# One graph layer with attention and a two-choice mixture of experts on one core: merged router matmuls, new orders of a hand-scheduled loop, 71 blocks a pass, and beta 3 added by VectorE

## The chip, the cores and the metric

The kernel runs on one NeuronCore of one Trainium2 chip. TensorE multiplies, VectorE and ScalarE work element by element, GpSimd does some element work and issues the indirect DMAs, and SyncE issues all other DMAs. The metric is the time of one execution on the device in microseconds (us), as the median of several runs. Lower is better.

## The reference

The input x has 128 graphs of 128 nodes with 256 features, and one adjacency matrix `adj` (128 x 128) serves all graphs. What is computed, cut down:

```python
n = layernorm(x)
lam = eigvalsh(adj)[-1] + 1e-8
h  = layernorm((2*adj/lam - I) @ n @ Wc + bc) * g1 + be1
x1 = relu(h) + n
q, k, v = x1 @ Wq, x1 @ Wk, x1 @ Wv                 # 4 heads of 64
o  = softmax(mask(q @ k.T / 8, adj > 0)) @ v @ Wo + bo
x2 = layernorm(x1 + o) * g2 + be2
m  = gelu(x2 @ W1 + b1) @ W2 + b2                   # hidden size 512
x  = x + (layernorm(x2 + m) * g3 + be3)
t  = layernorm(x)                                   # 16384 tokens
rw, re = top_k(softmax(t @ router_w.T), 2)          # 8 experts
out = x + t + sum over the 2 choices: rw * (gelu(t @ w1[e] + b1[e]) @ w2[e] + b2[e])
```

## The kernel before

**Two stages.** The first stage does everything up to the choice of experts. It takes 4 graphs (512 tokens) as a group, so there are 32 groups (`NG`). At its end each token's row (normalised values, weight, mean, standard deviation, where to go next) is scattered by indirect DMA into a DRAM table sorted by expert, once for each choice (`slots`). The second stage goes over that table in blocks of 256 rows, one pass for each choice, `NBLK = TOK // BLK + E` = 72 blocks a pass, 144 in all. A block is loaded, turned by TensorE (L2055), multiplied by the first weights (L2069, 12 matmuls) and by the second (L2087, 12 matmuls), and scattered into a partial sum or the output. A block number past the last real one works on a dummy region. The tables of up to 8 experts can fill at most (16384 + 8 x 255) // 256 = 71 blocks.

**The pipeline of the first stage.** `pipeline` runs the same body, a tick, on every engine. In tick u the code handles group u in its first part (`m0`), group u-1 in `m1`, and so on up to `m7` and, for a wait, `m9`. Ticks 0 to 9 are written out (the head, `fill`), ticks 10 to 31 are a loop, ticks 32 to 38 are written out (the drain). The order of the parts within a tick is written by hand for each engine, and it is what decides who waits for whom. TensorE's order in the loop is: second half of the attention values of m3 (`mix_values`, L1946), scores of m2 (L1931), second MLP matmul of m6 (`project` with `w_f2`, L1893), output projection of m3 (L1893), first half of the first MLP matmul of m5 (L1903), `logits` of m7 (L1956), its second half, `mix_graph` of m0 (L1884), values of m2 (L1918), turned probabilities of m2 (L1937), graph layer weights of m0 (L1918), first attention values, second turned probabilities, `ranks` of m7 (L1964, L1968), then q and k of m1 (L1903). Four PSUM tensors of two banks, D0 to D3, are handed round between them.

**The work around it.** `logits` makes 6 matmuls of 8 columns for each of 4 graphs (three products of high and low half-precision parts over 2 chunks), 24 in all. `ranks` counts, by 14 matmuls of 16 columns, how many tokens before each one chose the same expert. VectorE scales the logits (`lg`, L1417), finds the top values (L1052, L1057), builds `oneh` (L1062) and `picked` (L1068), and adds the running `count`. GpSimd multiplies the attention probabilities by `rinv` in two halves (`normalise`, L563), adds `be3` to the residual `x_res` (L581, in the drain L601), and issues 8 indirect DMAs for each group (`scatter`, L569). `rinv` comes from VectorE at L1407 and L1428. SyncE issues the loads of x, of `x_res` and of the expert weights in pieces (`expert_piece`), and three DMA transposes for each tick: `x1s` (L459), `x2s` (L462) and `tT` (L465), each behind the VectorE operation that writes the low part (`x1r`, `x2r`, `tr`). Only VectorE and the drains of ScalarE and GpSimd have orders of their own outside the loop; TensorE and SyncE use the loop's order everywhere, and so does VectorE's head apart from its waits.

The lines quoted most:

```python
def scatter(g, j):                       # GpSimd, 2 indirect DMAs
if m5.active(NG):                        # GpSimd, L581
    pool.wait_ge(xres_loaded, m5.n(1, 16))
    pool.tensor_tensor(x_res, x_res, rows[:, BE3], ALU.add).then_inc(xres_ready, 1)
```

Of the kernel before, what the change touches and what calls it, by code (L numbers as in the profile page):

```python
# [91 lines left out]
def two_passes(eng, count, depth, tick, step):  # L92

    assert count % step == 0 and depth <= step
    for k in range(2):
        for u in range(k * count, k * count + step):
            tick(Group(eng, u), None)
        with eng.Fori(k * count + step, (k + 1) * count - 1, step) as i:
            cache = {}
            for u in range(step):  # L100
                tick(Group(eng, u, i, cache), k)
    for u in range(2 * count, 2 * count + depth - 1):
        tick(Group(eng, u), None)


def build_program(nc, x, adj, Wc, bc, g1, be1, Wq, Wk, Wv, Wo, bo, g2, be2, W1, b1, W2, b2, g3, be3,
# [20 lines left out]
    NBLK = TOK // BLK + E  # L127
# [9 lines left out]
    with ctx:  # L137
# [23 lines left out]
        w_rs = sb("w_rs", [P, 2, KC, E], F16)  # L161
# [63 lines left out]
        picked = sb("picked", [P, T, 2, E], F16)  # L225
# [33 lines left out]
        assert NBLK == (E + 1) * NROW  # L259
# [28 lines left out]
        piece_loaded = sem("piece_loaded")  # L288
        piece_lo = sem("piece_lo")
# [14 lines left out]
        stats_step = [sem(f"stats_step{i}") for i in range(5)]  # L304
        whitened = {i: sem(f"whitened{i}") for i in (1, 2, 3,)}
        scaled = {i: sem(f"scaled{i}") for i in (3,)}
# [21 lines left out]
        q_ready = sem("q_ready")  # L328
        k_done = sem("k_done")
        k_ready = sem("k_ready")  # L330
        v_done = sem("v_done")
        sc_done = [sem(f"sc_done{i}") for i in range(2)]
# [5 lines left out]
        pv_done = {i: sem(f"pv_done{i}") for i in (1,)}  # L338
        oT_ready = {i: sem(f"oT_ready{i}") for i in (1,)}
# [11 lines left out]
        xres_ready = sem("xres_ready")  # L351
# [17 lines left out]
        weight_step = sem("weight_step")  # L369
        mt_loaded = [sem(f"mt_loaded{i}") for i in range(NROW)]  # L370
# [19 lines left out]
        def split_jobs():  # L390
# [5 lines left out]
            jobs.append((None, [P, KC, E], w_rs[:, 0], w_rs[:, 1]))  # L396
# [15 lines left out]
        def _(sp):  # L412
# [37 lines left out]
            def tick(u):  # L450
                m0, m1, m2, m3, m5, m6, m7 = (u.back(k) for k in (0, 1, 2, 3, 5, 6, 7))
                if m0.active(NG, 1):
                    row = m0.n(0, T)
                    sp.dma_start(x_in[:, m0.par()], x_v[:, ds(row, T), :]).then_inc(x_loaded[m0.par()], 16)
                if m2.active(NG):
                    own_wait(sp, const_ready, (x1lo_ready, m2.n(1)))
# [3 lines left out]
                if m5.active(NG):  # L460
                    own_wait(sp, const_ready, (x2lo_ready, m5.n(1)))
                    sp.dma_start_transpose(turned(x2s), in_line(x2r)).then_inc(x2_turned, 16)  # L462
# [3 lines left out]
                if m0.active(NG):  # L466
                    at = piece_rows(m0)
                    if m1.active(NG):
                        sp.wait_ge(piece_lo, m1.n(1))
                    expert_piece(m0, at)  # L470
                if m6.active(NG):
                    row = m6.n(0, T)
                    sp.dma_start(x_res[:, :, :], x_v[:, ds(row, T), :]).then_inc(xres_loaded, 16)
# [5 lines left out]
            pipeline(sp, NG, 8, tick, 10)  # L479
# [13 lines left out]
            def moe_tick(u, k):  # L493
                b = u
                if b.active(2 * NBLK):
# [3 lines left out]
                    if b.has(NROW):  # L499
                        sp.wait_ge(y_ready, b.n(1 - NROW))  # L500
# [7 lines left out]
                if b.active(2 * NBLK) and (k == 1 or b.off >= NBLK):  # L508
                    if b.reg is None and b.off == NBLK:

                        for i in range(NY):
                            sp.wait_ge(y_scattered[i], 16 * TB * NBLK // NY)
# [15 lines left out]
        def _(pool):  # L528
# [5 lines left out]
            pool.memset(before_h[:, :], 1.0)  # L534
            pool.memset(ident[:, :], 0.0)
# [38 lines left out]
            def tick(u):  # L574
                m0, m1, m5, m6, m7 = (u.back(k) for k in (0, 1, 5, 6, 7))
                if m1.active(NG):
                    pool.wait_ge(rinv_ready[1], m1.n(1))
                    normalise(1).then_inc(prob_ready[1], 1)
                if m5.active(NG):
                    pool.wait_ge(xres_loaded, m5.n(1, 16))  # L580
                    pool.tensor_tensor(x_res[:, :, :], x_res[:, :, :], rows[:, BE3].unsqueeze(1).to_broadcast([P, T, D]), ALU.add).then_inc(xres_ready, 1)  # L581
                if m7.active(NG):
                    scatter(m7, 3)
                if m6.active(NG):
                    own_wait(pool, const_ready, (slot_ready, m6.n(1)))
                    scatter(m6, 0)
                    scatter(m6, 1)
                if m0.active(NG):
                    pool.wait_ge(rinv_ready[0], m0.n(1))
                    normalise(0).then_inc(prob_ready[0], 1)  # L590
                if m6.active(NG):
                    scatter(m6, 2)

            def drain_tick(u):
                m1, m5, m6, m7 = (u.back(k) for k in (1, 5, 6, 7))
                if m1.active(NG):
                    pool.wait_ge(rinv_ready[1], m1.n(1))
                    normalise(1).then_inc(prob_ready[1], 1)
                if m5.active(NG):
                    pool.wait_ge(xres_loaded, m5.n(1, 16))  # L600
                    pool.tensor_tensor(x_res[:, :, :], x_res[:, :, :], rows[:, BE3].unsqueeze(1).to_broadcast([P, T, D]), ALU.add).then_inc(xres_ready, 1)  # L601
                if m7.active(NG):
# [1517 lines left out]
```

## Time and profile before

| | before |
|---|---|
| median of 3 runs | 1876.81 us (1874.99 to 1877.84) |
| the profiled execution's own time | 1880.25 us |
| its span, first to last instruction | 1878.5 us |
| mean granted TensorE clock | 0.971 |
| PE busy | 1713.2 us (91%) |
| VectorE (DVE) busy | 1613.5 us (86%) |
| ScalarE (ACT) busy | 1452.0 us (77%) |
| GpSimd (POOL) busy | 824.7 us (44%) |

The span is 1.75 us shorter than the profiled execution's time, and that time is 3.4 us above the median. PE is the matmul part of TensorE. A share of busy time is an average over stages with different limits, so the rows below are taken by stage. Tick 0 begins on TensorE at 43.30 us, tick 10 at 370.14 us, tick 31 at 1156.65 us, and the first block of the second stage at 1368.44 us.

### The profile page before, as it was taken

How to read it: one execution, taken by the hardware profiler on the slowest of the kernel's cores; microseconds unless marked ns; L12 is line 12 of the kernel's file. 1: busy time of each engine (PE TensorE's matmuls, PEld its weight loads, DVE VectorE, ACT ScalarE, POOL GpSimd, SP SyncE). 2: the span in 40 equal slices, each digit the busy share in tenths (PEclk: the TensorE clock that was granted, in tenths of full speed). 3: DMA queues.
4: the chain of work that ended last, by engine and by line, in shares of the span. 5: the costliest groups of instructions: out<-in, count | busy, mean ns of one | idle time of the engine just before them, and what ended most of it. 6: DMA issues, size and time to landing. Idle time of an engine off the chain costs nothing.

```text
span 1878.5 us, 45740 instructions
## 1 busy us (share of the span) xinstructions
PE 1713.2 (91%) x13222; PEld 1316.6 (70%) x13223; DVE 1613.5 (86%) x4932; ACT 1452.0 (77%) x3544; POOL 824.7 (44%) x665
## 2 busy tenths in 40 slices
PE   6498999999999999999999999987089999899996
PEld 4366777777777777777777777664067787778775
DVE  5557799999999999999999999876668888788886
ACT  2468888888988888889888888865178998666664
POOL 0011123444344434443444353445436766566675
PEclk9899999999999999999999999998589999999998
DMA  5122244444444444445434543334545555477774
GB/s 131 48 48 52 65 85 112 109 102 109 111 105 102 107 119 103 97 109 122 100 97 107 126 102 81 94 87 119 141 144 178 175 168 164 150 228 234 229 233 124
DMA packets 349755, 231.01 MB, mean 123 GB/s; under 512 B 221291, under 2 KB 332909, under 8 KB 349552
## 3 DMA queue, kind: packets, MB, share of 16 engines
q1 hardware_dynamic: 323568, 162.54, 36.2%
q0 software_dynamic: 26112, 67.55, 10.3%
q8 instruction: 37, 0.61, 0.1%
q14 instruction: 38, 0.31, 0.1%
HBM read 99.49 MB, written 84.38 MB: 98 GB/s over the span
## 4 chain that ended last, share of the span: by engine, by line
PE 57%; DVE 27%; issue 8%; ACT 5%; DMA 2%; POOL 1%; SPq 1%; DVEq 0%; ACTq 0%; POOLq 0%
PE D L1893 11%; PE D L2087 11%; PE D L2069 10%; PE D L1903 10%; DVE st L923 6%; DVE oneh L1062 3%; PE D L2055 3%; PE D L1931 3%; PE D L1946 3%; DVE shifts L1413 2%; PE D L1918 2%; DVE xps L1047 2%; DMA tT<-tr 1%; DVE hb L1392 1%; DVE mv L929 1%
## 5 line engine op out<-in xcount | busy, mean ns | idle before, releaser
L563 POOL TENSOR_TENSOR prob<-prob,rinv 128x1024 f32<-128x1024 f32 x64 | 131.4, 2054 | 603.8 <-DVE rinv L1407 295.9
L569 POOL DMA_INDIRECT choice_rows<-row_out,slot_now x256 | 284.0, 1109 | 245.2 <-DVE row_out L1535 127.1
L2087 PE MATMUL D<-m_w,prob 128*128 x1728 | 222.1, 276 | 16.7 <-issue 13.3
L1893 PE MATMUL D<-w_f,hid 128*128 128x256 f32 x1024 | 229.6, 383 | 0.0
L1893 PEld LDWEIGHTS D<-w_f,hid 128*128 128x128 f32 x1024 | 196.9, 192 | 30.4
L2087 PEld LDWEIGHTS D<-m_w,prob 128*128 128x128 f16 x1728 | 157.2, 97 | 75.7 <-issue 48.7
L620 POOL DMA_INDIRECT partial_sums<-x,idx x144 | 163.5, 1136 | 99.6 <-DVE x L1813 60.1
L620 POOL DMA_INDIRECT out_dram<-x,idx x144 | 166.7, 1157 | 81.4 <-DVE x L1813 41.2
L643 ACT ACTIVATE prob<-prob,nmx 128x128 f32<-128x128 f32 x512 | 197.6, 393 | 4.8 <-DVE nmx L1097 4.7
L880 ACT ACTIVATE prob<-D,m_b 128x256 f16<-128x256 f32 x288 | 120.8, 470 | 90.4 <-PE D L2069 90.4
L1903 PE MATMUL D<-x2s,w_f 128*128 128x512 f16 x768 | 179.0, 384 | 4.5 <-DMA x2s<-x2r 3.0
L1903 PE MATMUL D<-x1s,w_qkv 128*128 128x512 f16 x768 | 172.6, 381 | 0.0
L1802 DVE SCALAR_TENSOR_TENSOR x<-D,m_b 128x512 f32<-128x512 f32 x144 | 99.5, 691 | 42.5 <-issue 40.6
L1903 PEld LDWEIGHTS D<-x2s,w_f 128*128 128x128 f16 x768 | 73.2, 98 | 87.8 <-DVE zb L1574 5.2
L1903 PEld LDWEIGHTS D<-x1s,w_qkv 128*128 128x128 f16 x768 | 73.5, 98 | 84.5 <-issue 2.4
L880 ACT ACTIVATE hid<-D,m_b 128x256 f32<-128x256 f32 x288 | 120.9, 479 | 0.0
L1792 DVE TENSOR_TENSOR prob<-hid,prob 128x512 f16<-128x512 f32 x144 | 99.5, 691 | 22.8 <-ACT hid L880 18.7
L1893 PE MATMUL D<-w_o,oT 128*128 128x256 f32 x512 | 115.7, 379 | 0.0
L2069 PE MATMUL D<-x2s,m_w 128*128 128x256 f16 x864 | 107.4, 274 | 5.3 <-DVE x2s L1786 5.3
L2069 PE MATMUL D<-x1s,m_w 128*128 128x256 f16 x864 | 108.9, 276 | 0.1
L1893 PEld LDWEIGHTS D<-w_o,oT 128*128 128x128 f32 x512 | 97.3, 190 | 16.2
L1946 PE MATMUL D<-pT,v 128*64 128x128 f32 x1024 | 101.2, 279 | 3.3 <-ACT pT L821 2.4
(423 smaller groups left out, 4286.3 us busy)
## 6 DMA issues: line engine op xcount, KB each, us to landing
x_in<-in_x_dram SPq DMA_DIRECT2D x32, 512.0 KB, 5.3
x_res<-in_x_dram SPq DMA_DIRECT2D x32, 512.0 KB, 4.8
row_out<-choice_rows SPq DMA_DIRECT2D x36, 260.0 KB, 2.8
row_out<-choice_rows SPq DMA_DIRECT2D x36, 258.0 KB, 2.8
x<-choice_rows SPq DMA_DIRECT2D x18, 260.0 KB
x<-choice_rows SPq DMA_DIRECT2D x18, 258.0 KB
hb<-partial_sums SPq DMA_DIRECT2D x18, 256.0 KB
yb<-partial_sums SPq DMA_DIRECT2D x18, 256.0 KB, 3.7
```

The source lines that it names most:

```text
L563: return pool.tensor_tensor(prob[:, jj], prob[:, jj], rinv[:, jj].unsqueeze(2).to_broadcast([P, 8, P]), ALU.mult)
L569: pool.indirect_dma_start(out=slots[k], in_=row_out[:, g.par(), j, FROM[k]:FROM[k] + WIDTH[k]], in_offset=None, out_offset=bass.IndirectOf ...
L620: pool.indirect_dma_start(out=(partial, out_rows)[part], in_=y_out[b.off % NY][:, j, :], in_offset=None, out_offset=bass.IndirectOffsetOnA ...
L643: last = act.activation(prob[:, jj, i], prob[:, jj, i], ACT.Exp, bias=nmx[:, jj, i:i + 1], scale=float(1 / np.sqrt(HD)), accum_out=rsum[:, ...
L880: last = act.activation(dst[:, m, 0:BLK], D1[:, b.par() * 512 + m * BLK:b.par() * 512 + (m + 1) * BLK], ACT.Gelu, bias=m_b1[:, ds(e * KC + ...
L923: last = dve.bn_stats(st[:, k, j], src[:, j])
L1792: dve.tensor_tensor(hS[:, b.par(), 1], hid[:, 2 * b.par():2 * b.par() + 2, 0:BLK], hS[:, b.par(), 0], ALU.subtract).then_inc(mh_lo, 1)
L1893: last = pe.matmul(bank[:, j * D:(j + 1) * D], lhs[:, c, j * P:(j + 1) * P], w[:, c], start=False, stop=(j % 2 == 1 and c == chunks - 1))
L1903: last = pe.matmul(bank[:, m * GT:(m + 1) * GT], w[:, a, c, col + m * P:col + (m + 1) * P], parts[:, b, c], start=(n == 0), stop=(n == len ...
L1946: last = pe.matmul(bank[r * HD:(r + 1) * HD, col:col + P], v[:, g.par(), 2 * jj + j, h * HD:(h + 1) * HD], pT[:, r * 4 + j * 2 + m], start ...
L2069: last = pe.matmul(D1[:, b.par() * 512 + m * BLK:b.par() * 512 + (m + 1) * BLK], m_w[:, 0, a, ds(e * ES + c * D + m * P, P)], tS[b.par()][ ...
L2087: last = pe.matmul(D2[:, b.par() * 512 + j * D:b.par() * 512 + (j + 1) * D], hS[:, b.par(), p, c, j * P:(j + 1) * P], m_w[:, 1, a, ds(e * ...
```

## The change

**Router matmuls.** `w_rs` is stored so that the high and low parts of the router's weights lie side by side. `logits` then makes one matmul of 16 columns with the high part of the tokens and one of 8 columns with the low part, for each of 2 chunks and 4 graphs: 16 in all. VectorE adds the two sets of columns with one `tensor_reduce`, and the factor 1/64 moves into ScalarE's `exp`. `ranks` runs over all graphs at once: 5 matmuls of 80, 64, 48, 32 and 16 columns.

**Orders.** The loop bodies of all five engines are rewritten in another order, and the PSUM tensors are handed out anew. TensorE's tick now runs: `logits` m7, values m2, first MLP half m5, turned probabilities m2, `mix_graph` m0, second MLP half m5, first attention values m2, `ranks` m7, graph layer weights m0, second turned probabilities m2, q and k m1, second attention values m2, scores m1, second MLP matmul m5, output projection m2. Every engine gets a head of its own (`fill_tick`) and, but for small differences, a drain of its own (`drain_tick`). On GpSimd the 8 scatters of a group stand together ahead of the two `normalise`. On SyncE the order is `x1s`, piece, load of x, `tT`, `x_res`, `x2s`. In ScalarE's head the normalised x of m0 now stands ahead of the first exponentials of m2 (before: behind them).

**Blocks.** `NBLK` is 71 instead of 72, and `two_passes` writes out the first 7 blocks of each pass, where it wrote 8, ahead of a loop over 64.

**Beta 3.** The addition of `be3` to `x_res` moves from GpSimd to VectorE, ahead of the multiplication of `zb` by `g3`.

```diff
-    NBLK = TOK // BLK + E
+    NBLK = (TOK + E * (BLK - 1)) // BLK
@@ logits
-                    for a, b in PARTS:
+                    for b in range(2):
                         for c in range(KC):
-                            last = pe.matmul(bank[:, j * E:(j + 1) * E], t_v[:, b, c, j], w_rs[:, a, c], ...)
+                            last = pe.matmul(bank[:, j * 2 * E:(j * 2 + 2 - b) * E], t_v[:, b, c, j],
+                                             w_rs[:, c, 0:2 - b].rearrange("p a e -> p (a e)"), ...)
@@ ranks
+                F, flags = 2 * E, picked[:, :, :, :].rearrange("p j k e -> p (j k e)")
+                pe.matmul(bank[:, 0:(T + 1) * F], before_h[:, :], flags, start=True, stop=False)
+                for i in range(1, T + 1):
+                    last = pe.matmul(bank[:, i * F:(T + 1) * F], ones_h[:, :], flags[:, 0:(T + 1 - i) * F],
+                                     start=False, stop=(i == T))
@@ VectorE, loop
+                    dve.wait_ge(whitened[2], m4.n(1))
+                    dve.tensor_tensor(x2[:, m4.par(), HALVES[0]], yb[:, HALVES[0]], row(G2), ALU.mult)
+                    dve.reciprocal(rinv[:, 0], rsum[:, 0]).then_inc(rinv_ready[0], 1)
+                    dve.tensor_tensor(x2[:, m4.par(), HALVES[1]], yb[:, HALVES[1]], row(G2), ALU.mult)
+                    dve.tensor_scalar(nmx[:, 1], mx[:, 1], -float(1 / np.sqrt(HD)), None, ALU.mult)
...
+                    dve.reciprocal(rinv[:, 1], rsum[:, 1]).then_inc(rinv_ready[1], 1)
+                    one_hot().then_inc(choice_step, 1)
+                    dve.scalar_tensor_tensor(out=rstd[:, 3], in0=nt[:, 3], scalar=1.5, in1=root0[:, 3], ...)
+                    dve.tensor_tensor(d_top[:, :], top[:, :, 1], top[:, :, 0], ALU.subtract)
...
+                    dve.wait_ge(xres_loaded, m6.n(1, 16))
+                    dve.tensor_tensor(x_res[:, :, :], x_res[:, :, :], row(BE3, ALL), ALU.add)
@@ SyncE, loop
+                    sp.dma_start_transpose(turned(x1s), in_line(x1r)).then_inc(x1_turned, 16)
+                    expert_piece(m2, at)
+                    sp.dma_start(x_in[:, m0.par()], x_v[:, ds(row, T), :]).then_inc(x_loaded[m0.par()], 16)
@@ GpSimd
-                    pool.tensor_tensor(x_res[:, :, :], x_res[:, :, :], rows[:, BE3]..., ALU.add)
```

## Rows read from the trace of the kernel before

**Rows 1.** Busy time by stage: stretch, its length, PE, PEld, DVE, ACT, POOL, clock
```profile
43.30:183.15 139.85, 105.58 (x729) 78.49 (x730) 85.47 (x233) 84.10 (x243) 12.93 (x7) 0.91 0.21 50
...
370.14:1156.65 786.51, 780.77 (x5966) 588.52 (x5964) 762.15 (x2584) 698.82 (x1744) 323.86 (x232) 1.00 0.43 106
...
1256.51:1343.76 87.25, 47.11 (x315) 31.06 (x311) 56.53 (x258) 42.98 (x79) 44.41 (x38) 0.79 0.44 108
```

**Rows 2.** Timeline of TensorE in one tick of the loop: start, us, instruction, idle before
```profile
568.70 0.18 PE L1964 MATMUL D<-picked,before_h 128*128 128x16 f16 x1 [0.27 <-DVE picked L1068]
...
569.07 5.34 PE L1903 MATMUL D<-x1s,w_qkv 128*128 128x512 f16 x24
...
591.66 0.75 PE L1956 MATMUL D<-w_rs,tT 128*128 128x8 f16 x24
592.27 2.75 PE L1903 MATMUL D<-x2s,w_f 128*128 128x512 f16 x12
```

**Rows 3.** Timeline of VectorE in the same tick
```profile
563.28 2.44 DVE L1062 TENSOR_TENSOR oneh<-eighth,topf 128x32 f32<-128x32 f32 x2
565.64 1.21 DVE L1443 TENSOR_TENSOR zb<-zb,rows 128x1024 f32<-128x1024 f32 x1
...
568.38 0.27 DVE L1068 TENSOR_TENSOR picked<-oneh,sign 128x32 f16<-128x32 f32 x2
...
585.39 0.69 DVE L1357 TENSOR_TENSOR zb<-D,x 128x512 f32<-128x512 f32 x1 [0.61 <-PE D L1893]
...
593.07 0.19 DVE L1407 RECIPROCAL rinv<-rsum 128x8 f32<-128x8 f32 x1
593.18 0.64 DVE L1409 SCALAR_TENSOR_TENSOR x<-hb,x 128x512 f32<-128x512 f32 x1
593.74 1.86 DVE L1413 SCALAR_TENSOR_TENSOR shifts<-mv,rstd 128x4 f32<-128x4 f32 x1
595.52 0.18 DVE L1417 TENSOR_SCALAR lg<-D 128x32 f32<-128x32 f32 x1
```

**Rows 4.** Timeline of GpSimd in the same and the next tick
```profile
561.44 1.89 POOL L563 TENSOR_TENSOR prob<-prob,rinv 128x1024 f32<-128x1024 f32 x1 [0.89 <-DVE rinv L1428]
563.30 2.37 POOL L581 TENSOR_TENSOR x_res<-x_res,rows 128x1024 f32<-128x1024 f32 x1
...
593.35 2.22 POOL L563 TENSOR_TENSOR prob<-prob,rinv 128x1024 f32<-128x1024 f32 x1 [13.52 <-DVE rinv L1407]
```

**Rows 5.** The chain that ended last, in the head: start us, us, what
```profile
87.18 3.19 ACT prob L643 x16
90.36 1.98 ACT x L662 x4
...
98.68 0.87 PE D L1937 x8
...
105.14 5.18 PE D L1903 x24
110.33 1.51 PE D L1946 x16
111.84 1.11 PE D L1931 x16
...
116.70 3.19 ACT prob L643 x16
```

**Rows 6.** The same chain in the drain
```profile
1302.93 1.90 DVE topf L1645
...
1315.62 6.71 DMA tT<-tr
```

**Rows 7.** Groups of instructions of the drain: busy us, mean ns
```profile
L1645 DVE CAST topf<-topi 128x8 f32<-128x8 uint32 x7 | 5.6, 797 | 0.1
```

**Rows 8.** Busy time of L2055 alone (4 matmuls a block): stretch, length, PE
```profile
1640.00:1840.00 200.00, 36.00 (x240) 28.14 (x240) 1.00 0.77 230
```

**Rows 9.** DMA issues: times issued, KB each, median us to landing
```profile
x_in<-in_x_dram SPq DMA_DIRECT2D x32, 512.0 KB, 5.3
...
x1s<-x1r SPq DMA_TRANSPOSE x32, 4.3
```

More of the change, by code:

```diff
@@ new lines, in drain_tick @@
+            def drain_tick(u):
+                m2, m3, m5, m6, m7 = (u.back(k) for k in (2, 3, 5, 6, 7))
+                if m2.active(NG):
+                    own_wait(sp, const_ready, (x1lo_ready, m2.n(1)))
+                    sp.dma_start_transpose(turned(x1s), in_line(x1r)).then_inc(x1_turned, 16)
+                if m6.active(NG):
+                    row = m6.n(0, T)
+                    if m7.active(NG):
+                        sp.wait_ge(xn_ready, m7.n(0, 2, 2))
+                    sp.dma_start(x_res[:, :, :], x_v[:, ds(row, T), :]).then_inc(xres_loaded, 16)
+                if m2.active(NG):
+                    at = piece_rows(m2)
+                    if m3.active(NG):
+                        sp.wait_ge(piece_lo, m3.n(1))
+                    expert_piece(m2, at)
+                if m5.active(NG):
+                    own_wait(sp, const_ready, (x2lo_ready, m5.n(1)))
@@ L478, in _ @@
             sp.wait_ge(const_ready, 1)
-            pipeline(sp, NG, 8, tick, 10)
+            pipeline(sp, NG, 8, tick, 10, fill=fill_tick, drain=drain_tick)
             zeroed = NG + NG // 2
@@ L499, in moe_tick @@
                     if b.has(NROW):
-                        sp.wait_ge(y_ready, b.n(1 - NROW))
+                        early = b.reg is not None and k == 0 and b.off < NROW
+                        sp.wait_ge(y_ready, b.n((2 if early else 1) - NROW))
                     row = sp.value_load(blk_row[0:1, ds(b.n(), 1)], min_val=0, max_val=ROWS - BLK)
@@ L572, in scatter, with fill_tick @@
                         .then_inc(scattered[g.par()], 16)
[L574 to L583, printed above, removed]
+            def fill_tick(u):
+                m0, m6 = (u.back(k) for k in (0, 6))
                 if m6.active(NG):
-                    own_wait(pool, const_ready, (slot_ready, m6.n(1)))
+                    own_wait(pool, const_ready, (weights_ready, m6.n(1)))
                     scatter(m6, 0)
                     scatter(m6, 1)
+                    scatter(m6, 2)
+                    scatter(m6, 3)
                 if m0.active(NG):
@@ L1067, in pick @@
                 for k in range(2):
-                    last = dve.tensor_tensor(picked[:, :, k], oneh[:, :, k],
+                    last = dve.tensor_tensor(picked[:, 0:T, k], oneh[:, :, k],
                                              sign[:, :].unsqueeze(1).to_broadcast([P, T, E]), ALU.mult)
```

1653 lines of the change are left out of this document (971 added, 682 removed).

## The prediction

> **What bounds the kernel now.** I read the busy times by stage first. In the loop, ticks 10 to 31, 21 ticks take 786.51 us, 37.45 us each, and TensorE is busy for 780.77 us of it, 37.18 a tick [rows 1]. VectorE is busy for 762.15, 36.29 a tick. So TensorE bounds the loop and VectorE is 0.9 us behind it. The timelines of one tick show that both wait once for the other: TensorE 0.27 us for `picked` ahead of `ranks` [rows 2], VectorE 0.61 us for the MLP's second matmul [rows 3]. The reader is to see a ring in that: VectorE from 585.39 to `picked`, TensorE from `ranks` to the end of L1893, and round again in 37.45. Nothing gets faster unless the ring, VectorE and TensorE all do.
>
> Of VectorE's busy time a part is no work. `shifts` on 4 elements took 1.86 us, and two `oneh` of 32 elements took 2.44 [rows 3], where two like them (`picked`) took 0.27. GpSimd's timeline has the reason: the `normalise` of 593.35 ends at 595.57 and `shifts` at 595.60; the `x_res` add of 563.30 ends at 565.67 and `oneh` at 565.72 [rows 3, 4]. By starts, `shifts` lost 595.52 - 593.74 - 0.08 = 1.70 and `oneh` 565.64 - 563.28 - 0.19 = 2.17. The second `normalise` (561.44) cost VectorE only about 0.1.
>
> The head's first five ticks take 139.85 us with TensorE busy for 105.58 [rows 1]: a chain of waits. From tick 7 on TensorE is full. At the end of the drain, 87.25 us for four ticks have 47.11 of TensorE [rows 1], another chain. The second stage is TensorE's: 4 of its 12 + 12 + 4 matmuls mark a block, and 240 of them in 200 us are 60 blocks, 3.33 us each [rows 8].
>
> **Blocks: -6.7.** One block fewer in each of two passes, both dummies: 2 x 3.33 = 6.7 us on the path that sets the end. Only the first load behind the written-out blocks of pass one waits for a later block, with 7 blocks of cover (23 us for a load of some 3). Bounds: 6 to 8.
>
> **Router matmuls: TensorE -0.41 a tick.** 24 `logits` take 592.27 - 591.66 = 0.61, 25 ns each; 16 take 0.41, saving 0.20. The 14 of `ranks` take 569.07 - 568.70 = 0.37, 26 ns each [rows 2]. Five, some with 80 columns, take between 5 x 26 = 0.13 and, at the pitch of a 512-column matmul scaled to 80 columns or not below it, 0.2; I take 0.16, saving 0.21. TensorE's own need falls from 37.18 less the modelled tail to about 36.6. That helps only if VectorE lets it.
>
> **Beta 3 and the locks: VectorE about +0.7 a tick.** The add on VectorE costs what the 1024-element `zb` product does, 1.21 with an overlap of some 0.08 with its neighbour, so 1.13 [rows 3]; the new reduction of the logits about 0.03 more than the scaling. GpSimd's add goes, and with it 2.17 of stall. But the order decides what stands under the two `normalise`. The first starts right behind `rinv`; one half of `x2` slips in ahead, as L1409 does now, and then comes `nmx` on 8 elements, SBUF to SBUF. I expect it held until 2.46 us after `rinv`, as `shifts` is (595.53 - 593.07) [rows 3], a loss of 1.76. The second is followed by `oneh`, `rstd`, `d_top` and `shifts`, all with two SBUF inputs: a loss of 1.80, where the old order has 0.1, because the low part of `xps` (one PSUM input) and the statistics run under it. So stalls go from 3.97 to 3.56, work up by 1.16. VectorE needs 36.29 - 3.97 + 1.16 + 3.56 = 37.04, plus its small waits on itself, today 37.45 - 36.29 - 0.61 = 0.55: 37.6 a tick. Bounds: with `nmx` not held 35.8, below TensorE's 36.6; with both held and one more late thing, 38.5.
>
> The Trainium skill (SBUF — State Buffer, "Who interferes with whom") says that VectorE and GpSimd share one pair of ports as an exclusive lock, and that an instruction with two SBUF inputs or in a two-port mode contends while one with a single SBUF input outside those modes does not. The trace agrees with the first half, and by it both `nmx` (a two-port mode) and the small two-input operations are held in the new order; were they not, a tick would be TensorE's 36.6.
>
> Everything else in the loop I cost at nothing, with thin cover. The wait for `xps` low: from `zb` to its end 16.8 us of VectorE, stalls included, then 20.3 of TensorE from the graph weights to the end of L1893, 37.1. The transpose of `x1s`: 15.6 + 4.3 [rows 9] + 0.4 + 16.1 = 36.4. ScalarE: from the aggregate of `mv` to the end of the `yb` normalisation about 12.9, against 12.8 on VectorE. None is over 37.6, all are near it. I take 37.6: +0.15 x 22 ticks = **+3.3**.
>
> **Head: -11.** Now one ring of ticks 2 to 4 runs through the first exponentials (3.19), the normalised x (1.98), `mix_graph`, v, the graph weights, q and k, the scores, and back: 116.70 - 87.18 = 29.5 us [rows 5]. In the new head the normalised x stands ahead of the exponentials, so that `mix_graph` doesn't hang on them. The ring is then: first mask and maximum 2.6 (from the end of L1931 at 112.95 to 116.70 is 3.75, less 1.13 for the second mask), exponentials 3.2, `rinv` and `normalise` 2.5, turned probabilities 0.9 and their copies 1.2, second exponentials 3.2, `normalise` 2.3, turned 1.1, q and k 5.2, attention values 1.5, scores 1.1, some 1 of latency: 25.8. That is 3.7 less for each of three ticks, 11. The terms are the rows' durations [rows 3 to 5]; copies and latency are estimates between them. Ticks 5 to 9 are full and follow the loop, which I cost at nothing. Bounds: 0 (the transpose or VectorE's new order takes the chain's place) to 18 (five ticks).
>
> **Drain: -5.** Four ticks between logits take 87.25, 21.8 each [rows 1], in a ring that the transpose of `tT` (6.71) is part of [rows 6]. In it `topf` on 8 elements took 1.90 once, and 0.80 as a mean of seven [rows 6, 7], held by GpSimd's `x_res` add; that is 0.7 of hold, since a free one takes 0.1 as other 8-element operations do. The add now runs on VectorE, mostly under the transpose. 8 fewer logits at the ring's head give 0.2, and weights taken after the additions and not between them some 0.3. So 1.2 a tick, 5 in four. Bounds: -9 to +3 (the load of `x_res`, issued only once the last is used, lands 5 us later, about when it is wanted).
>
> **Sum.** -6.7 + 3.3 - 11 - 5 = -19.4 us. From the profiled execution's 1880.25 us that is 1860.9; it stands 3.4 above the median of the runs, so the median should be 1876.8 - 19.4 = **1857.4**.
>
> **Rivals.**
> *A, the forecast:* VectorE bounds the loop at about its old pace, the ends and the blocks give the gain: 1857, own range 1845 to 1868. Chance 0.42.
> *B, VectorE is not the bound:* `nmx` isn't held, or the holds fall on times in which it would wait anyway. Then a tick is TensorE's 36.6 to 36.9, 0.7 less than now: -0.7 x 22 = -15, in the five full ticks of the head another -3, with -22.7 from the rest: 1836. For it: 8 elements are little, and I saw nothing of that form under a `normalise`. Against: the hold of `topf`, 8 elements too, with one input [rows 6, 7]. Chance 0.28.
> *C, slower: the load of x comes late.* SyncE now issues it behind the `x1s` transpose and the pieces, about 5 us after `x1r` low, which ends at 28 in VectorE's tick. It takes 5.3 to land [rows 9]: 28 + 4.6 + 5.3 = 37.9, and VectorE's first statistics want it at 37.9. Today it is issued in the middle of the tick before. Each us later costs 27 ticks x 1 us. With 1 us late, +27 - 22.7 = +4, 1881, the point from which it decides being 0.9; with 1.5 late, 1895. For it: no slack, and everything behind VectorE's first operation shifts with it. Against: with T longer, it hides itself in part. Chance 0.15.
> *D, the new orders of head and drain give nothing:* only blocks and the loop count, -6.7 + 3.3: 1873. For it: two bounds at 0 above. Chance 0.15.
>
> **How the numbers follow.** From 1881 (C) to 1836 (B): the range 1833 to 1882 leaves out B's lower tail and C with over 1 us, some 2 in 10. A measurement can tell about 0.2% (3.8 us) from no change. Faster: all of A and B and half of D, 0.78. Same: half of D and a little of C, 0.09. Slower: 0.13.
>
> **What would show it.** In the profile after: L1893's gaps in the loop, that is, a tick of 37.6 with PE below 36.8 busy in it and a few tenths of idle time before the graph weights or `ranks`; `nmx` of the second half at 1.8 us and `rstd` or `oneh` at 1.8 us behind the two `rinv`; `x_res` at 1.2 us on VectorE; ticks 2 to 4 about 26 apart; drain ticks of about 20; 568 instead of 576 turned matmuls at L2055. A tick under 37.0 is B, one over 38 with VectorE waiting for the x load is C. I am wrong if the head does not shorten, or if ScalarE shows up as the engine that VectorE waits for.

## The result: 0.5% faster, less than half of the forecast

| | before | changed |
|---|---|---|
| median | 1876.81 us | 1868.17 us (1866.17 to 1870.31, 5 runs) |
| ratio to before, 95% interval | | 0.9949 [0.9939, 0.996] |
| the profiled execution's own time, span | 1880.25, 1878.5 | 1866.17, 1864.4 |
| PE, VectorE, ScalarE, GpSimd busy | 1713, 1614, 1452, 825 | 1690, 1618, 1443, 739 |

The change gives 8.6 us where 19.4 were forecast. The two profiled executions stand 14.1 us apart, more than the medians: that of before lies 3.4 above its median, that of the changed kernel 2.0 below. So the changed kernel was profiled a second time (r1 below), and the sums by stage use both traces. One of the five runs of r7 below took 2250.35 us at a granted clock of 0.746; its median of 1861.60 counts that run, its ratio does not, and the median of the other four is 1860.8. The stages are cut at three marks: the first second-MLP matmul of group 0 (`w_f2`), that of group 26, and the last `ranks`.

| stretch | before | changed | r1, the same again | forecast |
|---|---|---|---|---|
| start to `w_f2` of group 0 | 204.50 | 200.73 | 202.39 | -11 |
| 26 ticks | 973.03 | 974.48 | 974.69 | +3.3 |
| to the last `ranks` | 169.40 | 163.00 | 165.52 | -5 |
| to the end of the span | 531.6 | 526.2 | 523.8 | -6.7 |

By the means of the last two, the head gave 2.9, the loop cost 1.6 and the drain gave 5.1. The trace of r5 below, which has the old first stage, confirms the old side: 204.49, 973.27 and 168.59. The last stretch says 6.6, but it is known badly: in the twelve later traces of kernels with 71 blocks it took between 523.3 and 529.1.

**Stages.** The next rows are the changed kernel's busy time by stage: stretch, its length, PE, PEld, DVE, ACT, POOL, clock. They are the head's ticks 0 to 4, 17 ticks of the loop (14 to 30), and the four ticks between logits 27 and 31, and answer to [rows 1].

```profile
43.38:174.14 130.76, 98.42 (x704) 73.85 (x704) 80.89 (x223) 77.20 (x212) 11.38 (x6) 0.92 0.20 47
517.37:1154.98 637.61, 624.15 (x4542) 470.19 (x4540) 627.26 (x2109) 564.22 (x1411) 223.48 (x170) 1.00 0.43 107
1257.69:1335.22 77.53, 44.20 (x248) 28.65 (x246) 56.57 (x262) 44.18 (x80) 33.49 (x32) 0.81 0.43 113
```

A tick of the loop is 637.61 / 17 = 37.51 us (before 37.45, forecast 37.6). TensorE is now busy for 36.71 of it, VectorE for 36.90. The drain's ring is 19.4 us a tick, from 21.8. The head's first row is 9.1 shorter than before, but the tick's order has changed too: `mix_graph`, which marks it, now stands earlier in the tick. By a mark that means the same work, `w_f2` of group 0, it is 2 to 4.

**VectorE in the loop.** Timeline: start, us, instruction, idle before. It answers to [rows 3]. `nmx` is the scaled and negated maximum that the second exponentials need, `d_top` the difference of the two top logits. A hold is the time for which a VectorE instruction stands still until GpSimd's ends.

```profile
573.88 1.23 DVE L1521 TENSOR_TENSOR prob<-D,cap 128x1024 f32<-128x1024 f32 x1 [0.29 <-PE D L2126]
...
584.49 0.20 DVE L1578 RECIPROCAL rinv<-rsum 128x8 f32<-128x8 f32 x1
584.61 0.64 DVE L1580 TENSOR_TENSOR x<-yb,rows 128x512 f32<-128x512 f32 x1
585.16 1.86 DVE L1582 TENSOR_SCALAR nmx<-mx 128x8 f32<-128x8 f32 x1
...
592.73 0.20 DVE L1635 RECIPROCAL rinv<-rsum 128x8 f32<-128x8 f32 x1
592.85 0.24 DVE L1230 TENSOR_TENSOR oneh<-eighth,topf 128x32 f32<-128x32 f32 x2
593.00 0.15 DVE L1641 SCALAR_TENSOR_TENSOR rstd<-nt,root 128x4 f32<-128x4 f32 x1
593.08 1.87 DVE L1644 TENSOR_TENSOR d_top<-top 128x4 f32<-128x4 f32 x1
```

Both holds are there as forecast, beside GpSimd's two `normalise`, which answer to [rows 4]:

```profile
584.77 2.23 POOL L620 TENSOR_TENSOR prob<-prob,rinv 128x1024 f32<-128x1024 f32 x1 [4.76 <-DVE rinv L1578]
593.01 1.92 POOL L620 TENSOR_TENSOR prob<-prob,rinv 128x1024 f32<-128x1024 f32 x1 [6.01 <-DVE rinv L1635]
```

`nmx` takes 1.86 and ends when the first `normalise` does (587.00). Behind the second `rinv`, `oneh` and `rstd` slip in before GpSimd starts at 593.01, and `d_top`, on 4 elements, takes the whole hold.

**The low part of `xps` and TensorE.** First VectorE's end of the ring with the beta 3 addition behind it, then TensorE's wait for it.

```profile
560.67 1.22 DVE L1215 TENSOR_TENSOR xps<-D,xps 128x1024 f16<-128x1024 f32 x1
561.81 1.22 DVE L1673 TENSOR_TENSOR x_res<-x_res,rows 128x1024 f32<-128x1024 f32 x1
```

```profile
560.90 0.26 PE L2159 MATMUL D<-picked,ones_h 128*128 128x64 f16 x4
561.95 0.61 PE L2073 MATMUL D<-bias_h,spread_h 128*128 128x512 f16 x2 [0.79 <-DVE xps L1215]
...
572.67 2.06 PE L2126 MATMUL D<-kT,qT 64*128 64x128 f32 x32
```

The reader is to see one ring. From the end of `xps` low at 561.89 TensorE works without a pause to the first half of the scores. VectorE waits 0.29 for it and starts the masks at 573.88: 12.0 us. VectorE then needs until 561.89 + 37.51 = 599.40 for its next `xps` low: 25.5 us. The sum is the tick. Both holds lie in the 25.5; the beta 3 addition stands behind `xps` low, in the 12.0.

**TensorE in the head,** ticks 3 and 4.

```profile
115.43 2.05 PE L2079 MATMUL D<-LT,x 128*128 128x128 f32 x16
117.32 2.78 PE L2113 MATMUL D<-w_qkv,x1s 128*128 128x256 f16 x24
121.62 1.07 PE L2132 MATMUL D<-ident,prob 128*128 128x128 f32 x8 [1.52 <-POOL prob L620]
123.86 1.58 PE L2141 MATMUL D<-pT,v 128*64 128x128 f32 x16 [1.18 <-ACT pT L795]
...
129.14 1.09 PE L2132 MATMUL D<-ident,prob 128*128 128x128 f32 x8 [0.54 <-POOL prob L620]
130.07 5.34 PE L2098 MATMUL D<-x1s,w_qkv 128*128 128x512 f16 x24
...
145.01 1.16 PE L2079 MATMUL D<-LT,x 128*128 128x128 f32 x8 [1.61 <-ACT x L720]
```

And ScalarE there:

```profile
123.22 0.59 ACT L795 ACTIVATE pT<-D 128x512 f32<-128x512 f32 x1
123.69 0.40 ACT L701 ACTIVATE prob<-prob,nmx 128x128 f32<-128x128 f32 x1
...
140.92 2.08 ACT L720 ACTIVATE yb<-yb,shifts,rstd 128x256 f32<-128x256 f32 x4 [1.45 <-DVE shifts L1313]
142.90 2.06 ACT L720 ACTIVATE x<-x_in,shifts,rstd 128x256 f32<-128x256 f32 x4
144.87 0.39 ACT L701 ACTIVATE prob<-prob,nmx 128x128 f32<-128x128 f32 x1
```

The last row is the start of the next first exponentials. What they need, VectorE's `nmx`, had been there since 141.08:

```profile
140.92 0.16 DVE L1322 TENSOR_SCALAR nmx<-mx 128x8 f32<-128x8 f32 x1
```

Ticks are 27.6 and 29.6 apart (`mix_graph` at 87.84, 115.43, 145.01), not 25.8. The first exponentials of these ticks start at 87.70, 115.28 and 144.87. From 115.28 to the end of the next `nmx` it is 25.8 us, the forecast's ring to the digit; but ScalarE starts the exponentials only at 144.87, 3.8 later, since the normalised `yb` and x stand ahead of them, and their `shifts` come from VectorE within 0.2 us of `nmx`. In the tick before, which has no `yb` yet, it is 25.5 to the end of `nmx` (113.15) and 2.1 for x alone. So the normalised x, which the forecast took off the ring ahead of `mix_graph`, is on it ahead of the exponentials, and from tick 4 on `yb` with it.

Another part of the ring is longer than in the kernel before, but the forecast had it. The second exponentials (123.69) stand behind the copies of the turned first half; so the second `normalise` is late, the second turned half waits for it 0.54, and from the first turned half to q and k it is 130.07 - 121.62 = 8.45 us, where the forecast's terms add up to 8.7. In the kernel before it was 104.98 - 98.52 = 6.46.

### The profile page after: what moved, and what is told of

Its sections match the earlier page's. It is cut to its first block and busy times, and to the rows that moved or that the text cites. A ratio compares the mean times of both kernels' runs of the same rounds, so it can differ in the third digit from the quotient of the medians.

```text
span 1864.4 us, 44274 instructions
## 1 busy us (share of the span) xinstructions
PE 1689.8 (91%) x12622; PEld 1297.4 (70%) x12623; DVE 1617.9 (87%) x4952; ACT 1442.7 (77%) x3532; POOL 738.6 (40%) x630
## 5 line engine op out<-in xcount | busy, mean ns | idle before, releaser
L626 POOL DMA_INDIRECT choice_rows<-row_out,slot_now x256 | 280.1, 1094 | 387.4 <-DVE row_out L1708 251.6
L1996 DVE SCALAR_TENSOR_TENSOR x<-D,m_b 128x512 f32<-128x512 f32 x142 | 98.2, 691 | 39.4 <-issue 38.1
L2141 PEld LDWEIGHTS D<-pT,v 128*64 128x64 f32 x1024 | 86.4, 137 | 30.5 <-issue 24.6
```

Source lines behind the costliest of these rows:

```text
L626: pool.indirect_dma_start(out=slots[k], in_=row_out[:, g.par(), j, FROM[k]:FROM[k] + WIDTH[k]], in_offset=None, out_offset=bass.IndirectOf ...
L1996: dve.scalar_tensor_tensor(out=y, in0=D2[:, b.par() * 512:(b.par() + 1) * 512].rearrange("p (j n) -> p j n", j=TB), scalar=1 / WS, in1=m_b ...
L2141: last = pe.matmul(bank[r * HD:(r + 1) * HD, col:col + P], v[:, g.par(), 2 * jj + j, h * HD:(h + 1) * HD], pT[:, r * 4 + j * 2 + m], start ...
```

## The experiments

Thirteen runs, r1 of the changed kernel itself. Each was compared with the kernel before in the same session, whose median there was 1877.92 us (r1 to r4), 1879.24 (r5 to r8), 1877.70 (r9 to r12) and 1879.55 (r13).

| run | median us | ratio to before [95%] | tick |
|---|---|---|---|
| r1 changed, again | 1870.01 | 0.9958 [0.9944, 0.9971] | 37.51 |
| r2 no holds | 1848.72 | 0.9837 [0.9824, 0.985] | 36.55 |
| r3 changed, 72 blocks | 1870.95 | 0.9963 [0.9951, 0.9975] | 37.51 |
| r4 exponentials ahead of x | 1883.38 | 1.0034 [1.002, 1.0047] | 37.51 |
| r5 before, 71 blocks | 1874.26 | 0.997 [0.9959, 0.9981] | 37.46 |
| r6 beta 3 on GpSimd | 1880.21 | 1.0003 [0.9994, 1.0012] | 37.51 |
| r7 r2, old router matmuls | 1861.60 | 0.9903 [0.9889, 0.9917] | 36.96 |
| r8 `yb` last | 1888.23 | 1.0046 [1.0033, 1.0059] | 37.51 |
| r9 r2, head reordered | 1862.39 | 0.9913 [0.9899, 0.9927] | 36.55 |
| r10 r2, ranks later in the drain | 1847.04 | 0.9838 [0.9824, 0.9851] | 36.55 |
| r11 r9 and r10 | 1859.06 | 0.9903 [0.9888, 0.9918] | 36.55 |
| r12 second hold alone off | 1847.88 | 0.9842 [0.9828, 0.9855] | 36.55 |
| r13 r10, r9's head in ticks 0 to 4 | 1841.40 | 0.9799 [0.9785, 0.9812] | 36.55 |

**r1, the changed kernel once more.** 

> The changed kernel once more, nothing edited. The profiled execution of the kernel before lay 3.4 us above its median, that of the changed kernel 2.0 below, so the two profiles differ by 14.1 us where the medians differ by 8.6. If that is spread between executions, this run's median is 1866 to 1870 and a second profile shows the ticks of the loop at 37.5 again and the extra microseconds in one place that varies. If the sum of the profile is the true one, the difference of medians comes out near 14.

The median is 8 below before again, so the spread was between executions. Two places vary: `mix_graph` of tick 1 came 19.7 us after that of tick 0 in one trace and 21.1 in the other, and the first drain tick took 38.1 and 40.5.

**r2, the holds taken away.**

```diff
+                    dve.tensor_scalar(nmx[:, 1], mx[:, 1], ...).then_inc(score_step[1], 1)
                     dve.tensor_tensor(x2[:, m4.par(), HALVES[0]], yb[:, HALVES[0]], row(G2), ALU.mult)
                     dve.reciprocal(rinv[:, 0], rsum[:, 0]).then_inc(rinv_ready[0], 1)
                     dve.tensor_tensor(x2[:, m4.par(), HALVES[1]], yb[:, HALVES[1]], row(G2), ALU.mult)
-                    dve.tensor_scalar(nmx[:, 1], mx[:, 1], ...).then_inc(score_step[1], 1)
...
-                    dve.reciprocal(rinv[:, 1], rsum[:, 1]).then_inc(rinv_ready[1], 1)
                     one_hot(); rstd; d_top; shifts
+                    dve.reciprocal(rinv[:, 1], rsum[:, 1]).then_inc(rinv_ready[1], 1)
```

> VectorE's nmx of the second half is made ahead of the first rinv, and the second rinv behind rstd, d_top and shifts, in the loop only. Theory (VectorE sets the tick, its masks wait for TensorE's scores and TensorE's graph weights wait for its low part of xps): the two holds of 1.8 us go, the tick falls until TensorE binds, from 37.51 to 37.51 - 0.79 of idle TensorE = 36.7, so 22 x 0.8 = 17.6 us less than the changed kernel, about 1850.5. Rival (TensorE or ScalarE sets the tick and the holds lie in slack): 37.5 again and 1868. If only a part of the holds goes because another VectorE instruction is now under the normalise, between the two.

21.3 us less than r1. The rows are VectorE's timeline and then the busy time of 17 ticks.

```profile
579.94 0.17 DVE L1576 TENSOR_SCALAR nmx<-mx 128x8 f32<-128x8 f32 x1
...
587.69 0.16 DVE L1641 TENSOR_TENSOR d_top<-top 128x4 f32<-128x4 f32 x1
...
589.27 0.81 DVE L1652 TENSOR_SCALAR row_out<-row_out 128x4 f32<-128x4 f32 x1
```

```profile
515.33:1136.66 621.33, 621.33 (x4541) 468.86 (x4540) 587.00 (x2109) 559.31 (x1411) 207.23 (x171) 1.00 0.45 110
```

The two operations take 0.17 and 0.16 instead of 1.86 and 1.87. A smaller hold has come for them: `row_out`, on 4 elements, took 0.15 in the changed kernel and takes 0.81 here, until the second `normalise`, now started earlier in VectorE's order, ends at 590.06. VectorE's busy time falls from 36.90 to 34.53 a tick, and TensorE is busy in every microsecond of the 17 ticks: 36.55 each. The rival is out. Two instructions moved by a few places are worth more than the whole change.

**r12, one hold alone.** Only the second of r2's moves.

> Changed kernel with the second rinv alone moved behind rstd, d_top and shifts in the loop; nmx is still held. If the ring runs through VectorE from the masks to the low part of xps and then TensorE from the graph weights to the scores (25.5 + 12.0 = 37.5), one hold less is 37.5 - 1.8 = 35.7, under TensorE's own 36.55, and the tick is 36.55 as in r2: 1849 to 1850. If the ring runs through ScalarE's second exponentials, which wait 1.0 us for nmx, the second hold is beside it: 37.5 and 1869.

The tick is 36.55 and the kernel as fast as r2, with `nmx` still held. So the ring is the one given above, and not the one through ScalarE's second exponentials. It is 1.05 shorter and not 1.8, since `row_out` is held here too: from the masks to the end of `xps` low VectorE takes 24.45 us instead of 25.5. With the 12.0 of TensorE that is 36.5, just under TensorE's own 36.55. VectorE waits for the scores in each of 17 ticks, and TensorE for nothing:

```profile
DVE prob L1521 <- PE D L2126: 7.1, 17, 0.5
```

**r6, beta 3 on GpSimd again.**

```diff
@@ GpSimd, loop and head (in the drain ahead of the scatters)
                     normalise(0).then_inc(prob_ready[0], 1)
+                    pool.wait_ge(xres_loaded, m4.n(1, 16))
+                    pool.tensor_tensor(x_res, x_res, rows[:, BE3], ALU.add).then_inc(xres_ready, 1)
@@ VectorE
-                    dve.tensor_tensor(x_res[:, :, :], x_res[:, :, :], row(BE3, ALL), ALU.add)
+                    dve.wait_ge(xres_ready, m6.n(1))
```

> Changed kernel, but beta 3 is added by GpSimd again, between its two normalise operations (loop and head; ahead of the scatters in the drain). VectorE's work falls by 1.13 us a tick. If VectorE sets the tick and nothing of it is held by the add, the tick is TensorE's, 36.6 to 36.7, and the kernel 18 us faster than the changed one, 1851. If GpSimd's add of about 2.3 us holds the addition of x and hb (two inputs in SBUF) that stands there, VectorE loses 1.4 to 1.9 for the 1.13 it saves, the tick is 37.8 to 38.3, and the kernel 6 to 17 us slower, 1875 to 1886.

Neither. VectorE's busy time in 17 ticks falls to the row below, 35.94 a tick from 36.90, and nothing is held by the addition, but the tick stays 37.51.

```profile
520.51:1158.20 637.69, 624.01 (x4542) 469.86 (x4541) 610.94 (x2092) 561.79 (x1411) 246.31 (x187) 1.00 0.43 107
```

VectorE spends the time saved in waits ahead of the masks (a wait of 0.7 for ScalarE's `root` and 0.5 for the scores), because the addition stood in that part of the tick in which TensorE, not VectorE, carries the ring. The expectation had taken VectorE as a whole for the bound. Of the 8 to 10 us that this kernel loses at least 6 are in the drain: from `w_f2` of group 26 to the last `ranks` it takes 171.82 us instead of 163.00 to 165.52. There GpSimd's additions do hold VectorE, in three ticks: `nh` and `std`, on 4 elements, take 2.32 and 2.33, and `x2r` takes 2.95 for 1.21. So on VectorE, beta 3 costs the loop nothing and saves the drain 6 to 9, against this place on GpSimd.

**r7, the old router matmuls in r2.** The 24 and 14 matmuls of before, and `lg` copied instead of added up.

> The kernel of r2 (no holds, tick 36.55, TensorE without a wait) with the 24 logits and 14 ranks matmuls of before. The prediction gave the merge 0.41 us of TensorE a tick. Now that TensorE sets the tick all of it should show: tick 36.96, and with 32 groups +13 against r2, 1862. Rival: the saving was no more than the 0.20 of the logits (1855), or TensorE hides the small ones (1849).

Tick 36.96 to the digit, and 12 to 13 us. TensorE is again busy throughout:

```profile
515.59:1143.91 628.32, 628.32 (x4830) 475.83 (x4829) 587.13 (x2109) 559.30 (x1411) 205.94 (x171) 1.00 0.43 108
```

The merge is worth 0.41 us a tick as soon as TensorE binds; in the changed kernel `logits` and `ranks` stand outside the 12.0 us of the ring that TensorE carries, and the merge ended in the 0.79 of idle time ahead of the graph weights.

**r3 and r5, the blocks.** `NBLK = TOK // BLK + E` in the changed kernel; 71 blocks, with the loop and its waits to match, in the kernel before.

> Changed kernel with 72 blocks a pass again. By the prediction two dummy blocks of 3.33 us each come back: +6.7 against the changed kernel, 1875, and the time from the last ranks to the end goes from 526.2 to 532.9. Rival: the seven written-out blocks instead of eight cost something of their own at the seam, then less than 5 comes back.

> The kernel before with 71 blocks a pass, nothing else of the change. The prediction's term: -6.7, 1870 beside 1876.8. Run r3, which put 72 back into the changed kernel, showed only +0.9 in the medians and 2.9 in the blocks' own stretch of the trace, and there eight blocks took 27.2 us with 71 and 26.8 with 72. If that belongs to where the loop over blocks is cut, this kernel gains 1 to 3 and its eight blocks take 27.2 too; if it belongs to the changed kernel alone, -6.7.

r3 is 0.9 above r1, r5 5.0 below before (3.6 to 7.7 by its interval). From the first block's turned matmuls to the last's it took 489.05 us in before and 485.3 in r3 (72 blocks); in all thirteen traces with 71, 481.2 to 486.2, median 484.2. The rows are the turned matmuls alone, from the first block to just behind the last, in r3 and then in r1:

```profile
1360.57:1848.00 487.43, 87.65 (x576) 68.38 (x576) 0.99 0.65 195
```

```profile
1362.44:1846.00 483.56, 86.25 (x568) 67.26 (x568) 0.99 0.65 194
```

8 matmuls are gone, that is, two blocks, and 3.9 us; but r9 and r11, with 71 blocks, took 486.2 and 485.3, so that this one pair of traces says little. As a mean of pass one, eight blocks take 27.1 to 27.3 us with 71 and 26.8 with 72 in r3. In the kernel before they take 27.1 with 72, and in r5 27.1 with 71: there the new cut of the loop costs nothing. By the medians the block saving is 1 us in the changed kernel and 5 in the kernel before. The interval of the latter, up to 7.7, contains the forecast's 6.7; r3 and r1 speak against it. The runs do not settle it.

**r4, the first exponentials ahead of x in the head.**

```diff
                     whiten(yb, yb, shifts[:, 2], rstd[:, 2])
-                    whiten(x0[:, m0.par()], x_in[:, m0.par()], ...)
                     exps(0).then_inc(exp_done[0], 1)
+                    whiten(x0[:, m0.par()], x_in[:, m0.par()], ...)
```

> In ScalarE's head the first exponentials stand ahead of the normalised x again, as before the change; all else as changed. The prediction put the whole head gain there: 3.7 us for each of three ticks, +11 against the changed kernel, 1879. What the trace of the changed kernel suggests: its ring of ticks 2 to 4 runs through the normalised yb and x (2.0 each) ahead of the exponentials; with the exponentials first it would run through x, mix_graph and v instead, 2.2 longer a tick, +6.6, 1875. Second rival: another ring (the transpose of x1s, q and k) has the same length, 0 to +2.

+13.4, more than both forecasts. `mix_graph` of ticks 2 to 5 comes 31.1, 32.6 and 33.4 apart (27.9, 29.6 and 29.1 in r1). The part of the change that the forecast put the head's gain into is worth 3 to 4 a tick, near the forecast's 3.7. The new order loses most of it again elsewhere: with the exponentials where they stood before, the new head is 12.9 us longer than the old (`w_f2` of group 0 at 217.4 instead of 204.5). A difference that the description of the change leaves out is part of it: in the kernel before the second exponentials follow the normalised x at once (x at 119.79, exponentials at 121.76); in r4, as in the changed kernel, they stand behind v and the copies (x at 121.15, exponentials at 131.47). How much of the 12.9 is theirs no run shows.

**r8, `yb` behind the exponentials.** Order x, exponentials, `yb`.

> Changed kernel, ScalarE's head in the order x, first exponentials, yb (changed: yb, x, exponentials). Theory: the ring of the head runs scores, masks, normalised yb and x, exponentials, normalise, and the normalised yb adds 2.0 us to the ticks from 4 on; graph 3 to 4 and 4 to 5 fall from 29.6 and 29.1 to 27.6, together -3.5 to -4, 1865 beside 1869. Rival: the late yb delays x2 and the MLP of tick 5, which gives it back, 0 to +2.

+18 against r1 by the medians, 16.5 by the ratios: a miss on both sides. In VectorE's head x2 = `yb` * g2 stands ahead of the x1 that q and k need. In ticks 3 and 4 together VectorE waits once for `yb`, 3.7 us, and TensorE then for the normalised probabilities:

```profile
DVE x L1348 <- ACT yb L720: 3.7, 1, 3.7
```

```profile
PE D L2133 <- POOL prob L620: 8.0, 2, 6.5
```

`yb` cannot leave ScalarE's ring alone, since VectorE's order is fixed on it. So no run measured what the ring would take without it.

**r9, the second exponentials off the head's ring.**

```diff
@@ TensorE, head
+                    split_rows(D0, w_c, xp_v, BIAS_C).then_inc(h_done, 1)
                     mix_values(m2, D2[:, 512:1024], 0).then_inc(pv_done[0], 1)
-                    split_rows(D0, w_c, xp_v, BIAS_C).then_inc(h_done, 1)
@@ ScalarE, head
                     v
+                    exps(1).then_inc(exp_done[1], 1)
                     the two copies of the turned first half
-                    exps(1).then_inc(exp_done[1], 1)
```

> The kernel of r2 with two moves in the head: TensorE's graph layer weights ahead of the first attention values, and ScalarE's second exponentials ahead of the copies of the turned probabilities. Theory: in the changed head the second exponentials stand behind the turned first half, so second normalise, second turned probabilities and q and k wait for them, and this ate what the earlier normalised x had won. From the times of ticks 2 to 4: turned first half at 0, graph weights 1 to 3.9, attention values to 5.4, second turned half to 6.9 instead of 8.4: 1.5 a tick in four ticks, -5 to -6 against r2, 1843. Rival: the transpose of x1s (4.3 behind the low part of x1r) is as long, 0 to -2.

+13.7 against r2, where -5 to -6 was expected, and yet the segment got shorter as the theory said:

```profile
122.01 1.06 PE L2131 MATMUL D<-ident,prob 128*128 128x128 f32 x8 [1.52 <-POOL prob L620]
...
127.93 1.09 PE L2131 MATMUL D<-ident,prob 128*128 128x128 f32 x8
128.86 5.34 PE L2097 MATMUL D<-x1s,w_qkv 128*128 128x512 f16 x24
```

From the first turned half to q and k it is 6.85, from 8.45, and the wait ahead of the second turned half is gone. `mix_graph` of tick 5 comes 3.6 us earlier, but 1.2 of it lies between ticks 0 and 1, which differ by as much between runs of the same code. Ticks 3 to 4 and 4 to 5 are 28.0 and 28.2 apart, from 29.6 and 29.1; tick 2 to 3 is 0.5 longer. So 1.6 and 0.9 are gained in two ticks and not 1.5 in each of four, and the 3.8 us of `yb` and x stay ahead of the exponentials (`nmx` at 139.87, exponentials at 143.66). The loss is in the full ticks 6 to 9, in which the MLP's matmuls fill TensorE as well. Busy time from `mix_graph` of tick 2 to that of tick 5, and of tick 6 to that of tick 9, in r9:

```profile
87.45:172.02 84.57, 74.97 (x565) 57.37 (x565) 58.69 (x159) 62.81 (x182) 11.37 (x6) 0.97 0.24 57
209.44:331.71 122.27, 112.19 (x798) 83.96 (x796) 102.23 (x346) 100.78 (x249) 30.50 (x22) 0.99 0.35 84
```

and r2:

```profile
89.01:175.58 86.57, 74.27 (x565) 56.58 (x565) 59.07 (x159) 62.56 (x182) 11.38 (x6) 0.98 0.23 56
212.96:325.51 112.55, 110.33 (x798) 82.80 (x796) 102.17 (x346) 99.52 (x249) 28.91 (x22) 1.00 0.38 91
```

The full ticks take 40.8 instead of 37.5, with TensorE idle for 10.1 us of 122 instead of 2.2; 8.4 of it, instead of 0.6, are waits for the normalised probabilities. Which of the two moves does that was not tried alone. The head is two stretches with different bounds, and one order for both is good in one of them.

**r10, ranks later in the drain.** TensorE's `ranks` of the drain moves behind the second turned half.

> The kernel of r2 with ranks behind the second turned probabilities in TensorE's drain. In the changed drain ranks waits twice 3.2 us for picked with all of TensorE's work behind it, which the loop does not; the first two ticks of the drain are 68.6 to 69.9 us, in the kernel before 65.4. If those waits are the loss, -4 to -6 against r2, 1844. Rival: VectorE, which needs the ranks in its own order, then waits and hands it on, 0 or slower.

The first drain ticks shorten as expected: `w_f2` of group 28 comes 67.0 us after that of group 26, from 70.0. Waits of TensorE for `picked` in the drain's first ticks, total, times, longest, in the changed kernel and in r10:

```profile
PE D L2157 <- DVE picked L1236: 8.8, 3, 3.2
```

```profile
PE D L2156 <- DVE picked L1236: 2.5, 1, 2.5
```

To the last `ranks` the trace has 3.6 less than r2 (161.98 for 165.57). Three traces with `ranks` later (r10, r11, r13) took 161.1 to 162.0 there, and eight with the changed order (the changed kernel, r1 to r4, r8, r9, r12) 163.0 to 165.6, so the move is worth 1 to 4. The medians differ by 1.7 and the intervals of the ratios overlap: the time is not shown to be shorter by this run alone, and the -4 to -6 expected is not reached.

**r11, both.** 

> Both of r9 and r10 in one kernel: if both work and lie in separate stretches the gains add, -9 to -12 against r2, 1838 to 1840; if one fails, the other's gain alone.

1859.06, neither of the two: r9's loss, with 3.3 of r10's gain on top.

**r13, two orders in the head.** r10, with r9's two moves made only while no MLP group is active.

```diff
+                if m0.active(NG) and not m5.active(NG):      # and the same split on ScalarE
+                    split_rows(D0, w_c, xp_v, BIAS_C).then_inc(h_done, 1)
```

> The kernel of r10 (no holds, ranks later in the drain) with r9's head order in ticks 0 to 4 alone, and the changed order in ticks 5 to 9. If the stretches want different orders, mix_graph of tick 5 comes 3.6 us earlier than in r10 and the full ticks keep 37.35, so -3 to -4, 1843 to 1844. If the gain is handed back when the MLP's ticks begin, the second MLP matmul of group 0 starts where it does in r10 and the time is r10's 1847.

1841.40, the fastest, 2.0% under before. `mix_graph` of tick 5 and `w_f2` of group 0 both come 3.0 earlier than in r10, and at group 26 it is still 2.9. The median is 5.6 under r10's, taken in another session; what goes beyond 3 lies behind group 26 in the traces and isn't explained. The same two stretches of r13:

```profile
87.87:172.49 84.62, 75.02 (x564) 57.40 (x564) 58.69 (x159) 62.81 (x182) 11.38 (x6) 0.96 0.24 57
209.87:322.43 112.56, 110.33 (x798) 82.71 (x796) 102.14 (x346) 99.53 (x249) 28.93 (x22) 1.00 0.38 91
```

The short ticks of r9 and the full ticks of r2, both.

## Why the prediction was wrong

**Head, -11: the step that failed.** Measured -2 to -4. The forecast replaced the old ring by a new one with the normalised x in front, and took its terms from rows of the old order. The swap that it costed is worth that much (r4: 13.4). But the step "so that `mix_graph` doesn't hang on them. The ring is then ... 25.8" took the normalised x off the ring and put nothing in its place. In ScalarE's new order x, and from tick 4 on `yb` too, stand ahead of the first exponentials, and VectorE releases them within 0.2 us of the moment at which the exponentials could start. That is 2.1 and 3.8 us a tick, and with the 25.5 and 25.8 up to `nmx` it gives the 27.6 and 29.6 measured. The forecast's other terms came out: it had the second exponentials behind the copies, 8.7 us for the 8.45 measured (r9 took 1.6 off them). It also took the rest of the new order as neutral, while r4 shows that apart from the swap the new head is 12.9 us longer than the old; only a part of that is traced to a place. The bound "0 to 18" held.

**Blocks, -6.7: open.** 1 by r3 and r1, 5.0 (3.6 to 7.7) by r5 and its kernel before. The count of blocks was right: 568 matmuls instead of 576. The price of one block, 3.33 over 60 blocks of the second pass, is near the 3.39 of the first. Whether the whole of it comes back the runs do not settle, and the bound "6 to 8" was too narrow for what was known.

**Loop, +3.3: right in the tick and in the holds, wrong in one term.** 37.51 a tick against 37.6, +1.6 in 26 ticks: half of the change that was forecast, from a tick that is right within 0.1. `nmx` held until the first `normalise` ends: yes, 1.86 for 1.8. Second `normalise`: the hold fell on `d_top`, with the size foreseen. That VectorE's side and not TensorE's 36.6 sets the tick: yes (r2, r12). That everything on VectorE counts, the +1.16 of beta 3 among it: no (r6). What counts is what stands between the masks and the low part of `xps`. The sum of VectorE's work came out near it because VectorE had almost no idle time in the other part either; that was luck, and r6 is where it fails. By the Trainium skill (SBUF — State Buffer, "Who interferes with whom") VectorE operations with two SBUF inputs contend with a GpSimd instruction that reads SBUF, those in a two-port mode contend too, and one with at most one SBUF input outside these modes does not. `d_top` (two inputs, 1.87) and `nmx` (one, 1.86) on the one side agree. On the other side, in r6 an addition with one input in PSUM took 0.67 and statistics 0.74 under GpSimd's addition, as without it.

```profile
590.10 0.74 DVE L1103 BATCH_NORM_STATS2 st<-zb 128x6 f32<-128x256 f32 x2
590.76 0.67 DVE L1599 TENSOR_TENSOR yb<-D,x 128x512 f32<-128x512 f32 x1
```

```profile
590.12 2.35 POOL L663 TENSOR_TENSOR x_res<-x_res,rows 128x1024 f32<-128x1024 f32 x1
```

**Router matmuls: right.** 0.41 a tick (r7: 36.96 - 36.55), and of no use in the loop while the ring binds.

**Drain, -5: right in sum, by luck,** -4 to -6: two parts that the forecast did not have cancel. The last four ticks gain 8 to 10 (77.5 and 79.3 for 87.4, more than the 5 forecast), and the first two give back about 4 (69.1 and 69.9 for 65.4; r5, with the old drain, took 63.8). There `ranks` waits for `picked` ahead of TensorE's other work, and moving it gives back 2 to 3 of the 4 (r10). No `topf` is held any more (0.17 at most), where `topf` took up to 1.90 before; how much of the gain is due to that no run shows by itself. In r6 the addition back on GpSimd costs the new drain 6 to 9, more than the 0.7 a tick of the forecast.

**The rivals.** B, TensorE's tick of 36.6, is what r2 has; by r12 it was one instruction's place away. C did not happen: VectorE waits for no load of x, which lands after 4.3 us. D, head and drain without a gain, 1873, lies 5 above the result, the forecast 11 below it.

## What to carry to other kernels

Cost an engine's work by where it stands on the ring, not by its busy sum: write down the two or three segments between the waits that close the ring, and count only what lies in them. When VectorE and GpSimd work side by side, place what was seen to run freely here, the statistics and operations with an input in PSUM, behind the instruction that starts GpSimd, and the small operations on SBUF (`nmx`, `d_top`, `row_out`) ahead of it. When the order of a head is changed, follow each engine's new order through one whole tick, separately for the ticks that wait and for those that are full; they may want different orders. What is moved out of one place of a ring has to be looked for in the others.

## What the runs showed of the hardware that was not expected

A held instruction of 4 elements costs as much as the rest of GpSimd's operation, here 1.7 us, but only the first one pays: those behind it start when GpSimd is done (`shifts` at 594.87 takes 0.15). What was issued in the 0.28 us between the start of `rinv` and GpSimd's start got through (`oneh` and `rstd` at 592.85 and 593.00). Kernels with the same code in a stretch differ between executions in few places: up to 1.5 us between ticks 0 and 1, 2.4 in the first drain tick, and nearly 6 in the second stage, while a tick of the loop repeats to 0.02.
